# Products with the memory banks in four matmuls of 64 rows and 256 columns instead of two of 128 rows and 512 columns

### What is the reference?

```python
q = proj(Wq)                                             # b h s d
sigma_q = elu(q) + 1.0
a_unnorm = einsum('bhsd,nhde->nbhse', sigma_q, memories)
norm = einsum('bhsd,nhd->nbhs', sigma_q, memory_norms)
a = a_unnorm / clip(norm, EPS, None)[..., None]
a = a * active[:, None, None, None, None]
weights = softmax(bank_weights, axis=-1)
combined = einsum('nbhse,hn->bhse', a, weights)
out = combined.transpose(0, 2, 1, 3).reshape(b, s, HID) @ Wo.T
```

### Which lines change?

The scheduler now plans, for each tile, two steps by half of the rows (n) instead of two by chunk (kc). A step consists of two matmuls, one for each chunk, of rows 64n to 64n+63 with those 256 columns (4 banks x 64) that belong to the heads of these rows, into the two halves of one PSUM bank. Its estimated time is 0.5 instead of 0.95. VectorE takes one such PSUM bank at a time and writes into the `scl` parts of both chunks; GpSimd's first addition of a tile waits for both VectorE steps.

```diff
--- before.py
+++ after.py
@@ -397,15 +397,16 @@
     ranks = spread(mid, hi, NT + 3)
     times = [next(ranks) for _ in range(NT + 3)]
     for i in range(NT):
-        for kc in range(KC):
-            u = KC * (NT * b + i) + kc
-            free = [(PE, "combT", *divmod(u // KC - 2, NT))] if u >= 4 else []
-            prior = lambda e: [(e, "main", (u - 1) // (KC * NT), (u - 1) // KC % NT, (u - 1) % KC)] if u else []
-            w.add(PE, times[i], 0.95, "main", b, i, kc, after=[(DVE, "sq", b, kc)], behind=prior(PE), banks=(0, 1, 2),
-                  emptied=(DVE, "main", b, i, kc))
-            w.add(DVE, times[i], 0.75, "main", b, i, kc, after=[(PE, "main", b, i, kc), (DVE, "wgt", b)] + free,
+        for n in range(2):
+            u = 2 * (NT * b + i) + n
+            free = [(PE, "combT", *divmod(u // 2 - 2, NT))] if u >= 4 else []
+            prior = lambda e: [(e, "main", (u - 1) // (2 * NT), (u - 1) // 2 % NT, (u - 1) % 2)] if u else []
+            w.add(PE, times[i], 0.5, "main", b, i, n, after=[(DVE, "sq", b, kc) for kc in range(KC)], behind=prior(PE),
+                  banks=(0, 1, 2), emptied=(DVE, "main", b, i, n))
+            w.add(DVE, times[i], 0.75, "main", b, i, n, after=[(PE, "main", b, i, n), (DVE, "wgt", b)] + free,
                   behind=prior(DVE))
-            w.add(POOL, times[i], 0.8, "main", b, i, kc, after=[(DVE, "main", b, i, kc)], behind=prior(POOL))
+            w.add(POOL, times[i], 0.8, "main", b, i, n, after=[(DVE, "main", b, i, k) for k in range(2)],
+                  behind=prior(POOL))
         t = NT * b + i - 2
         w.add(PE, times[i + 1], 0.6, "combT", b, i, after=[(POOL, "main", b, i, kc) for kc in range(KC)], banks=(3, 4),
               emptied=(ACTE, "combT", b, i))
@@ -1031,12 +1032,20 @@
                                                late["mnorm"][:, kc], start=True, stop=True)
                         mm.then_inc(filled[bank], 1)
                     elif kind == "main":
-                        b, i, kc = a
+
+                        b, i, n = a
                         if i == 0:
-                            out_of(pe, "mq", b, kc)
-                        bank = room(pe, kind, b, i, kc)
-                        pe.matmul(PS[:, bank], sig[:, b % 2, kc, i * P:(i + 1) * P], late["mem"][:, kc],
-                                  start=True, stop=True).then_inc(filled[bank], 1)
+                            for kc in range(KC):
+                                out_of(pe, "mq", b, kc)
+                        bank = room(pe, kind, b, i, n)
+                        half = slice(n * P // 2, (n + 1) * P // 2)
+                        for kc in range(KC):
+                            mm = pe.matmul(PS[:, bank, kc * NB * P // 2:(kc + 1) * NB * P // 2]
+                                           .rearrange("p (m c) -> p m c", m=NB),
+                                           sig[half, b % 2, kc, i * P:(i + 1) * P],
+                                           late["mem"][half, kc].rearrange("p (m c) -> p m c", m=NB)[:, :, half],
+                                           start=(kc == 0), stop=True, skip_group_check=True)
+                        mm.then_inc(filled[bank], 1)
                     elif kind == "combT":
                         b, i = a
                         pe.wait_ge(summed, KC * (NT * b + i + 1))
@@ -1530,16 +1539,17 @@
                         link(dve.tensor_tensor(wgt[:, b % 2], den[:], bankw[:].rearrange("p k n h -> p k (n h)")
                                                .unsqueeze(1).to_broadcast([P, NT, KC, NB * HP]), ALU.mult))
                     elif kind == "main":
-                        b, i, kc = a
-                        u = KC * (NT * b + i) + kc
-                        bank = made(dve, kind, b, i, kc)
-                        if u >= 4:
-                            made(dve, "combT", *divmod(u // KC - 2, NT))
+                        b, i, n = a
+                        t = NT * b + i
+                        bank = made(dve, kind, b, i, n)
+                        if t >= 2:
+                            made(dve, "combT", *divmod(t - 2, NT))
+                        heads = slice(n * HP // 2, (n + 1) * HP // 2)
                         dve.tensor_tensor(
-                            scl[:, u % 4].rearrange("p n (h d) -> p (n h) d", h=HP),
-                            PS[:, bank].rearrange("p (n d) -> p n d", d=MD),
-                            wgt[:, b % 2, i, kc].unsqueeze(2).to_broadcast([P, NB * HP, MD]), ALU.mult)\
-                           .then_inc(taken[bank], 1)
+                            scl[:, KC * (t % 2):KC * (t % 2) + KC].rearrange("p k m (h d) -> p (k m) h d", h=HP)[:, :, heads],
+                            PS[:, bank].rearrange("p (m h d) -> p m h d", h=HP // 2, d=MD),
+                            wgt[:, b % 2, i].rearrange("p k (m h) -> p (k m) h", m=NB)[:, :, heads]
+                            .unsqueeze(3).to_broadcast([P, KC * NB, HP // 2, MD]), ALU.mult).then_inc(taken[bank], 1)
                     elif kind == "join":
                         f, b, n = a
                         m = JOINED.index((f, b))
@@ -1644,7 +1654,9 @@
                     elif kind == "main":
                         b, i, kc = a
                         u = KC * (NT * b + i) + kc
-                        out_of(pool, kind, b, i, kc)
+                        if kc == 0:
+                            for n in range(2):
+                                out_of(pool, kind, b, i, n)
                         pool.tensor_tensor(scl[:, u % 4, 0:2], scl[:, u % 4, 0:2], scl[:, u % 4, 2:4], ALU.add)\
                             .then_inc(summed, 1)
 
```

### What does the profiler show before the change?

One profiled execution on the slowest core, in us unless ns is written; L12 is line 12 of the kernel. 1 busy time (PEld: TensorE's weight loads), 2 busy tenths in 40 slices (PEclk: granted clock), 3 DMA queues, 4 the chain that ended last, 5 costly groups with the idle time before them and its releaser, 6 DMA issues.

```text
span 626.5 us, 10857 instructions
## 1 busy us (share of the span) xinstructions
PE 509.9 (81%) x3382; PEld 342.5 (55%) x3382; DVE 391.0 (62%) x1109; ACT 282.8 (45%) x632; POOL 210.0 (34%) x234
## 2 busy tenths in 40 slices
PE   1397987888967959997899987999987868999960
PEld 0144655545634635674577754666645645777640
DVE  3799999669857865366344548767566463444462
ACT  4558887668834635642243341732322412343310
POOL 5402020430140040236334366256264363333320
PEclk9997997979987968998899999999969786999985
DMA  9750000200122110133433465310141234333673
GB/s 339 322 148 21 18 10 31 69 31 18 43 77 77 36 69 0 52 117 136 138 93 102 153 124 87 67 43 32 47 152 39 87 105 144 111 103 103 201 232 111
DMA packets 43687, 60.89 MB, mean 97 GB/s; under 512 B 5680, under 2 KB 38192, under 8 KB 42864
## 3 DMA queue, kind: packets, MB, share of 16 engines
q1 hardware_dynamic: 33648, 38.37, 19.6%
q0 software_dynamic: 9984, 21.83, 11.5%
HBM read 28.89 MB, written 25.00 MB: 86 GB/s over the span
## 4 chain that ended last, share of the span: by engine, by line
PE 58%; DVE 12%; issue 8%; another core or an unknown queue 4%; ACT 4%; DMA 4%; POOL 2%; SPq 1%; POOLq 0%; DVEq 0%; ACTq 0%
PE PS L992 13%; PE PS L1009 9%; PE PS L883 5%; PE PS L860 4%; PE PS L1038 4%; PE PS L1047 3%; PE PS L885 2%; PE PS L1001 2%; PE PS L941 2%; PE PS L973 2%; DVE smax L1289 2%; PE PS L1055 2%; ACT prob L1135 2%; DMA xin<-xs 2%
## 5 line engine op out<-in xcount | busy, mean ns | idle before, releaser
L1641 POOL DMA_INDIRECT ys<-yo,xin x78 | 75.1, 963 | 153.7 <-DVE yo L1512 148.0
L1289 DVE TENSOR_REDUCE smax<-PS 128x1 f32<-128x512 f32 (+3 forms) x176 | 105.1, 636 | 25.9 <-remote 12.2
L992 PE MATMUL PS<-wexp,xTt 128*128 x312 | 113.4, 489 | 2.1 <-issue 0.7
L1135 ACT ACTIVATE prob<-PS 128x512 f16<-128x512 f32 (+1 forms) x176 | 93.1, 558 | 41.7 <-PE PS L885 31.4
L1009 PE MATMUL PS<-wexp,hT 88*128 x312 | 85.0, 398 | 6.4 <-issue 4.1
L1626 POOL DMA_INDIRECT xs<-xn,pos x64 | 62.7, 979 | 67.3 <-DVE pos L1386 50.4
L883 PE MATMUL PS<-qT,kbd 128*128 128x512 f16 (+3 forms) x256 | 72.9, 323 | 14.8 <-ACT prob L1135 8.7
L1499 DVE SCALAR_TENSOR_TENSOR sg<-th,PS 128x176 f32<-128x176 f32 x78 | 26.2, 336 | 88.0 <-ACT th L1179 71.5
L860 PE MATMUL PS<-kbd,qT 128*128 128x512 f16 (+1 forms) x176 | 67.0, 397 | 10.4 <-DVE smax L1289 7.9
L992 PEld LDWEIGHTS PS<-wexp,xTt 128*128 128x128 f32 x312 | 57.4, 202 | 24.3 <-issue 8.1
L1009 PEld LDWEIGHTS PS<-wexp,hT 88*128 88x128 f32 x312 | 58.1, 199 | 21.1 <-issue 10.3
(11 more groups left out here) (192 smaller groups left out, 824.5 us busy)
## 6 DMA issues: line engine op xcount, KB each, us to landing
xin<-xs SPq DMA_DIRECT2D x78, 129.0 KB
kbd<-ys SPq DMA_DIRECT2D x10, 512.0 KB
wexp<-in_experts SPq DMA_DIRECT2D x4, 1216.0 KB, 17.1
xs<-zeros SPq DMA_DIRECT2D x32, 129.0 KB
xn<-xn SPq DMA_DIRECT2D x8, 512.0 KB, 3.3
xall<-ys POOLq DMA_DIRECT2D x6, 512.0 KB, 5.9
xall<-in_x SPq DMA_DIRECT2D x4, 512.0 KB, 7.7
kbd<-kT SPq DMA_DIRECT2D x64, 32.0 KB, 1.8
```

Of the source, the lines that this page charges most:

```text
L992: mm = pe.matmul(PS[:, bank, 0:2 * FI], xTt[:, j % NXT, kc * P:(kc + 1) * P], wexp[:, bass.ds(expert[f, j], 1), kc * 2 * FI:(kc + 1) * 2 * FI]
L1135: act.activation(prob[:, u % NPR, 0:nr * w], PS[:, bank, 0:nr * w], ACT.Exp, scale=ATT_SCALE)\
L1289: dve.tensor_reduce(smax[:, i, REP * g + r0:REP * g + r0 + nr], PS[:, bank, 0:nr * w].rearrange("p (r w) -> p r w", r=nr), AX.X, ALU.max). ...
L1641: pool.indirect_dma_start(ys[f], bass.IndirectOffsetOnAxis(xin[:, j % NXIN, D + 1:D + 2].bitcast(I32), axis=0), yo[:, j % NYO], None).then ...
```

### How fast was the old version?

| what | value |
|---|---|
| median of 3 runs | 628.98 us (627.1 to 633.23) |
| the profiled execution | 628.24 us, its span 626.5 us |
| TensorE (PE) busy | 509.9 us, 81% |
| TensorE weight loads (PEld) busy | 342.5 us, 55% |
| VectorE (DVE) busy | 391.0 us, 62% |
| ScalarE (ACT) busy | 282.8 us, 45% |
| GpSimd (POOL) busy | 210.0 us, 34% |
| first and last start of the products with the memory banks | 372.4 and 470.0 us |

### What happened to the run time?

Slower: a run takes 1.5% more time than it did.

| | before | changed |
|---|---|---|
| median of 10 runs each | 630.80 us | 640.30 us |
| ratio, 95% interval | | 1.0147 (1.0103 to 1.0191) |
| profiled execution | 628.24 us | 636.60 us |
| its span | 626.5 us | 634.8 us |
| TensorE busy | 509.9 us | 518.2 us |

Up to 366 us the two traces are alike (TensorE busy 295.89 and 295.94 us). The memory attention ends with its last residual addition, which starts at 485.5 us in the kernel before (not at about 475 us). It now starts 6.8 us later, of the 8.3 us by which the span grew.

A forecast was written before the change was run, and what follows sets the result against it. TensorE was taken to bound the memory part. 1.5 us saved by overlap and 1.6 us lost to the later first sum came to about zero, plus schedule noise: 628.5 us, range 619 to 637.

The forecast's parts named there:

- TensorE sets the time in the memory part: Memory part, 400 to 435 us: TensorE is busy 33.26 of 35.00 us, VectorE 25.27, so TensorE sets the time.
- Columns and passes stay as they are, with hidden weight loads: Memory products per tile: two of 512 columns become four of 256, 1.72 us either way, weight loads hidden.
- Only the last pass of one half can overlap the first of the other; 1.5 us saved: Memory products: overlap at most 0.215 us for each of 16 tiles, 3.4 us; with other matmuls between, 1.5 us counted.
- A change of height between products is free: Switches between half-height and full-height passes in the memory part: no cost counted in the expected sum.
- the way to slower: Half-height passes don't pipeline with full-height ones: up to 0.25 us at some 64 changes; slower by over 1%: 0.18.
- The late sum costs 4 x 0.4 = 1.6 us: A tile's first sum waits for both VectorE operations, delaying transposes up to 0.8 us; half counted at four batch ends.
- The rearranged schedule is noise around zero: The reordered static schedule brings some noise; no cost of its own was counted.
- The reserve for slower, 637 us: Half of the up to 0.25 us at each of some 64 height changes: 8 us, 637 us, the range's upper end.

### Why was the prediction wrong?

The prediction was 628.5 us, no change, in a range of 619 to 637; measured were 640.3 us against 630.8, 1.47% more (1.03 to 1.91).

**The main cause** is what dividing the work by half of the rows does around the products, for which their half height isn't needed: another static order, a first sum on GpSimd that waits for both VectorE steps of its tile, and twice as many matmuls. With each product put back to all 128 rows and everything else of the change kept, the kernel still took 1.28% more than before (0.46 to 2.09). One part of this is shown in the changed kernel's own order: that order with the old products and waits cost 0.54% (0.27 to 0.81), about a third of the loss. The other parts were measured in the old order: the late sum cost 0.73% (0.45 to 1.02), splitting each 512-column product into two of 256 columns, nothing else, cost 0.81% (0.53 to 1.09), and waiting for both chunks of the input cost nothing (1.0003). In the new order the late sum added 0.16 points, which the intervals don't resolve. What is left for the split there, the step from 0.70 to 1.28%, and what is left for half height, the step from 1.28 to 1.47%, aren't resolved either. Nor do the parts simply add up: in the old order late sum and split make 1.54%, against 1.67% measured with both (0.97 to 2.37), but in one trace each the memory attention, from its first product with the norms to its last residual addition, grew from 110.8 us to 115.5 with the late sum, to 116.5 with the split and to 115.8 with both.

**What it does in the trace.** The same stretch took 110.8 us before, 113.2 with the new order alone, 113.2 with the late sum added, 113.9 with the split added at full height, and 116.3 in the changed kernel. So in these single traces the new order costs 2.4 us and half height another 2.4. The first goes with a different place of the routing: the plan of the next stage's routing stands between the last VectorE steps and scatters stand before the last sums, and TensorE is idle for 1.75 and 2.38 us there. That this is the whole of what the order costs isn't shown. The second goes with TensorE's clock: over 372 to 492 us it was granted 0.92 before, 0.91 with the new order and full-height products, and 0.86 in the changed kernel.

Point by point:

- *TensorE sets the time in the memory part.* Right, but its clock was taken as fixed. What counts is also where it runs dry: in the changed kernel the clock was 1.00 from 466 to 470 us and 0.50 from 470.2 us on, where TensorE was idle for 1.75 us up to 470.66.
- *Columns and passes stay as they are, with hidden weight loads.* Right in price, wrong in what follows: split products kept 0.86 us for four passes, yet the split alone cost 0.81%, or 5.1 us on 629. The prediction gave it nothing. Why it costs this isn't settled.
- *Only the last pass of one half can overlap the first of the other; 1.5 us saved.* Wrong. Two adjacent steps of different halves took 1.07 us together, one took 1.06: full overlap, with the two products of one half issued ahead of the two of the other. The Trainium skill says so much in "TensorE: Matmul & The Clock Gate", Part 3, "The mechanism": matmuls in different row groups of the array run concurrently. The trace agrees, with eight passes in 1.07 us. But the order put only 8 pairs of steps (of different halves) next to each other, so the gain is an estimated 8 x 0.86 = 6.9 us.
- *A change of height between products is free.* The forecast had it so, and kept it for the way to slower, at up to 0.25 us for each of some 64 changes. It is 0.20 us at full clock. The 32 steps, two a tile, stand in 18 groups, so 36 changes cost an estimated 7.2 us, and gain and cost about cancel. The measured ratios with half and full height are 0.19 points apart (1.0147 and 1.0128, overlapping intervals). The count leaves out the clock, though, and failed elsewhere: with the scheduler's time for a step put back from 0.5 to 0.95 us it gave a gain of 3.1 us (11 pairs, 32 changes), and the kernel was 3.9% slower than before, at a clock of 0.79 over 372 to 492 us.
- *The late sum costs 4 x 0.4 = 1.6 us.* Mis-sized where it stands alone: in the old order it was 0.73%, or 4.6 us. In the new order it was 0.16 points, or 1 us, near the forecast, but not resolved.
- *The rearranged schedule is noise around zero.* This step failed first of all: it is a cost of 0.54%, or 3.4 us. The planned time of a step fell from 0.95 to 0.5 us and its dependencies grew, and the scheduler let the last batch pass the routing of the second, whose positions then came 18.5 us later (468.49 instead of 449.94 us).
- *The reserve for slower, 637 us.* It took the worst of the mechanisms one at a time. Several small costs of one sign met, and the range had no room for their sum.

That the order is delicate the other way too is shown by the half-height products in the order of before: 7.1% slower, where full-height ones in that order were 1.7% slower. There 48 changes of height meet 5 pairs, which by the count above is 5.3 us of some 44. The rest goes with the clock, 0.74 against 0.94 over 372 to 492 us; between 430 and 446 us TensorE was busy 16.00 of 16.00 us at a clock of 0.50, against 1.00 with full height.

### What carries over to other kernels?

Dividing a step of work in another direction changes more than its own duration: list the waits it joins together, the matmuls it multiplies, and what a static scheduler does with the new estimates, and price each, for here three such changes cost 0.5 to 0.8% each when made alone. Count pairs and changes of height before using half-height products, since an isolated one pays at both of its changes, but don't trust the count alone: with 5, 8 and 11 pairs the kernel was 7.1, 1.5 and 3.9% slower than before, in each case at a lower clock over 372 to 492 us (0.74, 0.86 and 0.79 for 0.92). Try the new order with the old instructions first: it is one run, and it tells the schedule's share apart from the instructions'.

### What did the runs show of the hardware that I had not expected?

- A step of four half-height passes takes 1.06 us and two adjacent steps of different halves take 1.07 us, although the passes of one half are issued in a block.
- Going from half-height to full-height products, or back, costs 0.20 us at full clock: 1.06 for 0.86, 1.09 for 0.89. At half clock a step took 2.00 us where twice 0.86 is 1.72, a difference of 0.28 us.
- Isolated half-height products among full-height work went along with a granted clock of 0.50 while TensorE was busy without a gap (16.00 of 16.00 us), in an order in which full-height products had 1.00 with 2.35 us of idle time. Over 372 to 492 us the clock was lower with half height in both orders: 0.74 for 0.94 and 0.86 for 0.91. What sets it wasn't isolated.
- Splitting a 512-column float32 product into two of 256 columns leaves its time on the chain at 0.86 us, but made the kernel 0.81% slower.
